# Modulation products moved from an MLP into the attention stage ahead of it, and one block border between stages instead of two

### Which function is being tuned?

```python
# layer 0
ada = (silu(cond) @ Wada.T + bada).reshape(Bs, 1, 6, C)
gamma1, gamma2, scale1, scale2, shift1, shift2 = [ada[:, :, i, :] for i in range(6)]
x = x + attn(_ln(x) * (scale1 + 1.0) + shift1) * gamma1
h = gelu_tanh((_ln(x) * (scale2 + 1.0) + shift2) @ Wfc1.T + bfc1)
x = x + (h @ Wfc2.T + bfc2) * gamma2
# layer 1: attention with a low-rank key and value and a sparse mask, on _ln(x) * (1 + scale) + shift
# layer 2: attention with rotary positions and a SwiGLU MLP, both on ada_rms(x)
# layer 3: eight small experts, a layer norm with scale and shift, an output projection
```

### Which lines change?

One border: semaphores of a stage live one stage longer and are cleared by SyncE at the start of the next block. The inverse root's first guess takes one VectorE operation instead of two. In cond, `x` is loaded in two transfers instead of four, the first modulation product stands ahead of the transposes, and GpSimd makes the halves of the rotary tables. In l0a, the products of l0m's three groups are computed near the end, the spread of gamma2 too. In l0m, the row copies and sums of the other two groups stand at its start.

```diff
+    def clear_past(self, sp):
+        for first, after in self.past.runs() if self.past else ():
+            sp.sem_clear(range(first, after))
+    def follow(self, scope):
+        if self.past:
+            self.past.sem_ctx.close()
+        self.past = scope
...
 def rsqrt_guess(v, y, x, a, it, magic=0x5F1FFFF9):
-    v.tensor_scalar(it, x.bitcast(I32), 1, None, ALU.logical_shift_right)
-    v.drain()
-    v.tensor_scalar(y.bitcast(I32), it, -1.0, float(magic), ALU.mult, ALU.add)
+    v.tensor_scalar(y.bitcast(I32), x.bitcast(I32), -0.5, float(magic), ALU.mult, ALU.add)
     v.drain()
...
@@ Norm.vector_rows (the bias of ScalarE's row, now behind the first row of VectorE)
-        else:
-            v.drain()
-            last = slice(n - 1, n)
-            v.scalar_tensor_tensor(R.rs4[:, 2, last], R.mv[:, last, 0], -1.0, R.rs4[:, 1, last], ALU.mult,
-                                   ALU.mult).then_inc(self.rs_done, 1)
+        v.drain()
...
+            if t == 0 and not self.rms:
+                last = slice(n - 1, n)
+                v.scalar_tensor_tensor(R.rs4[:, 2, last], R.mv[:, last, 0], -1.0, R.rs4[:, 1, last], ALU.mult,
+                                       ALU.mult).then_inc(self.rs_done, 1)
...
@@ condition
-                for t in range(NT):
-                    sp.dma_start(R.X[:, t, :], D["x"][t * P:(t + 1) * P, :]).then_inc(x_in[t], 16)
+                for i in range(2):
+                    sp.dma_start(R.X[:, 2 * i:2 * i + 2], D["x"][:, 2 * i:2 * i + 2]).then_inc(x_in[i], 16)
...
+                warm(14)
+                product(0)
                 for k in range(NK):
                     norm.tensor_turn(pe, k)
-                product(0)
                 product(1)
...
-                v.wait_ge(tab_act, 2)
-                v.tensor_copy(R.cos2[:, :, half:], R.cos2[:, :, 0:half])
-                v.tensor_scalar_mul(R.sin2[:, :, 0:half], R.sin2[:, :, half:], -1.0)
-        S.close()
+        R.follow(S)
...
@@ attention, SyncE
+                R.clear_past(sp)
...
+                    sp.dma_start(later_wmod[1], D["wmod"][LATER_GROUPS[1]]).then_inc(later_in[1], 16)
+                    sp.wait_ge(mod_mm, 3)
+                    sp.dma_start(later_wmod[0], D["wmod"][LATER_GROUPS[0]]).then_inc(later_in[0], 16)
+                    sp.wait_ge(xg_done, 1)
+                    sp.dma_start(bG[:], bcast_rows(D["gam_b"][1])).then_inc(g_in, 16)
+                    sp.wait_ge(st_later, 4 * (NG - 1))
+                    sp.dma_start(later_wmod[2], D["wmod"][LATER_GROUPS[2]]).then_inc(later_in[2], 16)
@@ attention, TensorE
+                    if is0 and n == WEIGH_AT[-1]:
+                        later_product(0, psS[0])
                     out_parts(n)
+                    if is0 and n == FINAL_AT[-1]:
+                        pe.wait_ge(mod_rows, 4)
+                        modulation_spread(pe, R.pick, rows, psS[1]).then_inc(mod_sum, 1)
+                        for x in (1, 2):
+                            pe.wait_ge(out_read, 2 + x)
+                            later_product(x, psA[x - 1])
...
-                for _ in () if is1 else range(13 if is0 else 5):
+                for _ in range(5 if is2 else 0):
                     pe.matmul(psT[0][:], R.identr[:], hTh[:, 0, :], start=True, stop=True)
@@ attention, ScalarE and VectorE
+                    if is0 and n - 1 == LAST_NORM_AT[-1]:
+                        act.wait_ge(mod_mm, 4)
+                        act.wait_ge(mod_sum, 3)
+                        act.activation(rows[:], psS[0][:], ACT.Copy).then_inc(mod_rows, 1)
...
+                if is0:
+                    v.wait_ge(mod_sum, 4)
+                    v.wait_ge(g_in, 16 * 3)
+                    v.tensor_tensor(bG[:], psS[1][:], bG[:], ALU.add)
...
@@ mlp, TensorE
-                norm.tensor_all(pe)
+                if not swiglu:
+                    norm.tensor_warm(pe, 4)
+                    for n in range(2):
+                        pe.wait_ge(mod_rows, n + 1)
+                        modulation_sums(pe, R.pick, rows[:, n], psM[n]).then_inc(mod_sum, 1)
+                    norm.tensor_warm(pe, 4)
+                else:
+                    norm.tensor_warm(pe, 14)
+                for k in range(NK):
+                    norm.tensor_turn(pe, k)
                 for s in range(NBLK):
                     up(s)
                     if s > 0:
                         down(s - 1)
-                    if not swiglu and s in (1, 3, 5):
-                        modulation(s // 2)
-                    if not swiglu and s in (2, 4, 6):
-                        sums(s // 2 - 1)
@@ mlp, ScalarE
+                for n in () if swiglu else range(2):
+                    act.activation(rows[:, n, :], psM[n][:], ACT.Copy).then_inc(mod_rows, 1)
                 norm.scalar_row(act)
...
-                    if not swiglu and s in (1, 3, 5):
-                        act.wait_ge(mod_mm, s // 2 + 1)
-                        if s > 1:
-                            act.wait_ge(mod_sum, s // 2)
-                        act.activation(rows[:], psM[0][:], ACT.Copy).then_inc(mod_rows, 1)
```

More of the change, by code:

```diff
@@ L56, in __init__ @@
         self.nc, self.ctx, self.tag, self.sems = nc, ctx, tag, []
+        self.sem_ctx, self.past = ExitStack(), None
     def sb(self, name, shape, dt=F32):
@@ L79, in sem @@
     def sem(self, name):
-        self.sems.append(self.ctx.enter_context(self.nc.semaphore(f"{self.tag}_{name}")))
+        self.sems.append(self.sem_ctx.enter_context(self.nc.semaphore(f"{self.tag}_{name}")))
         return self.sems[-1]
@@ L91, in _ @@
             def _(sp):
+                self.clear_past(sp)
                 for first, after in self.runs():
                     sp.sem_clear(range(first, after))
+        self.follow(None)
+        self.sem_ctx.close()
 def rsqrt_guess(v, y, x, a, it, magic=0x5F1FFFF9):
-    v.tensor_scalar(it, x.bitcast(I32), 1, None, ALU.logical_shift_right)
-    v.drain()
-    v.tensor_scalar(y.bitcast(I32), it, -1.0, float(magic), ALU.mult, ALU.add)
+    v.tensor_scalar(y.bitcast(I32), x.bitcast(I32), -0.5, float(magic), ALU.mult, ALU.add)
     v.drain()
@@ L233, in scalar_row, with tensor_warm @@
                        scale=R.rs4[:, 1, t:t + 1]).then_inc(self.xn_last, 1)
-    def tensor_warm(self, pe):
-        for _ in range(14 if self.rms else 12):
+    def tensor_warm(self, pe, times):
+        for _ in range(times):
             pe.matmul(self.banks[0][:], self.R.identr[:], self.R.hTh[:, 0, :], start=True, stop=True)
@@ L250, in tensor_all @@
     def tensor_all(self, pe):
-        self.tensor_warm(pe)
+        self.tensor_warm(pe, 12)
         for k in range(NK):
@@ L313, in condition @@
                                "mod_rows", "mod_sum"))
-        x_in = [S.sem(f"x_in{t}") for t in range(NT)]
+        x_in = [S.sem(f"x_in{i}") for i in range(2)]
         half = L2.D // 2
@@ L345, in _ @@
                                    base=0, pattern=[[-1, P]], channel_multiplier=1).then_inc(id_done, 1)
+                pool.wait_ge(tab_act, 2)
+                pool.tensor_copy(R.cos2[:, :, half:], R.cos2[:, :, 0:half])
+                pool.tensor_scalar_mul(R.sin2[:, :, 0:half], R.sin2[:, :, half:], -1.0)
             @block.scalar
@@ L379, in _, with warm @@
                 pe.wait_ge(c32_done, 1)
-                for _ in range(14):
-                    pe.matmul(pm[1][:, 0:256], R.ident[:], R.c32[:].rearrange("p i k c -> p (i k c)"), start=True, stop=True)
+                def warm(times):
+                    for _ in range(times):
+                        pe.matmul(pm[1][:, 0:256], R.ident[:], R.c32[:].rearrange("p i k c -> p (i k c)"), start=True,
+                                  stop=True)
+                warm(14)
+                product(0)
                 for k in range(NK):
                     norm.tensor_turn(pe, k)
-                product(0)
                 product(1)
@@ L388, in _ @@
                 sums(1)
-                for _ in range(5):
-                    pe.matmul(pm[1][:, 0:256], R.ident[:], R.c32[:].rearrange("p i k c -> p (i k c)"), start=True, stop=True)
+                warm(6)
             @block.vector
@@ L397, in _ @@
                 for t in range(NT):
-                    v.wait_ge(x_in[t], 16)
+                    v.wait_ge(x_in[t // 2], 16)
                     v.bn_stats(R.st6[:, t, :], R.X[:, t, :])
@@ L568, in attention @@
             qb = S.sb("qb", [P, C])
-            G, bG = S.sb("G", [P, C]), S.sb("bG", [P, C])
+            G, bG = S.sb("G", [P, C]), R.G1
             nrm = S.sb("nrm", [P, 4, 4 * 8])
@@ L586, in attention @@
             GROUPS = (NMOD, L0_SCALE2, L0_SHIFT2)
+            LATER_GROUPS = (NMOD + 1, L1_SCALE, L1_SHIFT)
+            later_wmod = [wmod[:, 0], S.room(R, "later_wmod", [P, NK, C], 48 * KB)[:],
+                          raw[:].rearrange("p t g w -> p (t g w)").rearrange("p (k c) -> p k c", k=NK)]
+            later_in = [S.sem(f"later_in{i}") for i in range(3)]
+            R.mod_ps = psA
```

(32 more changed lines are left out.)

### Where does the old version spend its time?

One profiled execution on the slowest core, in us unless ns is written; L12 is line 12 of the kernel. 1 busy time (PEld: TensorE's weight loads), 2 busy tenths in 40 slices (PEclk: granted clock), 3 DMA queues, 4 the chain that ended last, 5 costly groups with the idle time before them and its releaser, 6 DMA issues. The chain is left out here.

```text
span 561.5 us, 10619 instructions; the slowest of 8 cores (555.8 to 561.5 us)
## 1 busy us (share of the span) xinstructions
PE 507.0 (90%) x3749; PEld 415.6 (74%) x3749; DVE 349.2 (62%) x1048; ACT 310.9 (55%) x736; POOL 137.7 (25%) x141
## 2 busy tenths in 40 slices
PE   6797999999998899999988999899868989999896
PEld 5496878667776677777867867778647869999684
DVE  3686586688665624533276765765679557686564
ACT  1455987878850624334035879996457345554341
POOL 0002583654110113711311450000043001212050
PEclk9898999999998999999999999999979999999999
DMA  8693000240000994220050053000510076460000
GB/s 202 199 235 104 1 2 2 76 151 2 1 2 11 289 346 171 75 76 0 1 187 3 2 176 145 1 2 1 178 48 2 2 269 227 180 225 1 19 2 37
DMA packets 9892, 51.29 MB, mean 91 GB/s; under 512 B 2288, under 2 KB 3184, under 8 KB 5744
## 3 DMA queue, kind: packets, MB, share of 16 engines
q1 hardware_dynamic: 9552, 50.60, 26.6%
q10 hardware_dynamic: 288, 0.02, 0.0%
HBM read 50.09 MB, written 0.52 MB: 90 GB/s over the span
## 5 line engine op out<-in xcount | busy, mean ns | idle before, releaser
L1308 ACT ACTIVATE l0a_prob<-l0a_prob,l0a_nmin 128x512 f32<-128x512 f32 x64 | 46.0, 720 | 9.5 <-DVE l0a_nmin L1516 9.5
L1516 DVE CUSTOM_DVE_ANT_0 l0a_prob<-l0a_psS,l0a_mask 128x512 f32<-128x512 f32 x64 | 42.6, 685 | 1.7 <-issue 1.7
L2061 DVE TENSOR_TENSOR res_l0m_wl<-res_l0m_stage,res_l0m_wh 128x1024 fp32r<-128x1024 f32 x14 | 18.7, 1341 | 35.6 <-ACT res_l0m_wh L2023 35.6
L1105 PE MATMUL l0a_psT<-res_ident,l0a_prob 128*128 128x128 f32 x256 | 39.3, 276 | 0.5 <-ACT l0a_PT L1317 0.5
L2121 POOL TENSOR_TENSOR l0m_hidl<-l0m_hid,l0m_hidh 128x512 fp32r<-128x512 f32 x16 | 20.8, 1300 | 71.0 <-DVE l0m_hidh L2080 71.0
L1105 PEld LDWEIGHTS l0a_psT<-res_ident,l0a_prob 128*128 128x128 f32 x256 | 30.5, 141 | 7.7 <-issue 2.4
L1317 ACT ACTIVATE l0a_PT<-l0a_psT 128x512 f32<-128x512 f32 x48 | 28.4, 591 | 12.4 <-PE l0a_psT L1105 12.1
L1964 PE MATMUL l2m_psG<-res_hTh,res_l2m_wh 128*128 128x256 f32 x124 | 34.7, 280 | 0.0
L1964 PE MATMUL l2m_psG<-res_hTh,res_l2m_wl 128*128 128x256 f32 x124 | 34.6, 279 | 0.0
L1964 PE MATMUL l2m_psG<-res_hTl,res_l2m_wh 128*128 128x256 f32 x124 | 34.6, 279 | 0.0
L2023 ACT ACTIVATE res_l0m_wh<-res_l0m_stage 128x1024 fp32r<-128x1024 f32 x14 | 14.7, 1055 | 32.2 <-PE l0m_psY L1975 27.9
(11 more groups left out here) (507 smaller groups left out, 1582.8 us busy)
## 6 DMA issues: line engine op xcount, KB each, us to landing
res_l2m_stage<-in_l2m_w SPq DMA_DIRECT2D x8, 1536.0 KB, 6.6
res_l0m_stage<-in_l0m_w SPq DMA_DIRECT2D x8, 1024.0 KB, 6.3
l1a_wmod<-in_wmod SPq DMA_DIRECT2D x4, 1024.0 KB, 6.7
l0a_wmod<-in_wmod SPq DMA_DIRECT2D x3, 1024.0 KB, 5.8
l0m_wmod<-in_wmod SPq DMA_DIRECT2D x3, 1024.0 KB, 11.8
res_l_raw<-in_l_w SPq DMA_DIRECT2D x1, 3072.0 KB, 16.6
res_l_raw<-in_l1a_w SPq DMA_DIRECT2D x1, 2432.0 KB, 22.2
res_l_raw<-in_l2a_w SPq DMA_DIRECT2D x1, 2304.0 KB, 13.0
```

Of the source, the lines that this page charges most:

```text
L1105: mm = pe.transpose(psT[m % 2][:, c * P:(c + 1) * P], prob[:, m % NP, k0:k0 + P], R.ident[:])
L1308: act.activation(p, p, ACT.Exp, bias=nmin[:, n % NP:n % NP + 1], scale=-1.0, accum_out=ssum[:, n:n + 1]).then_inc(exp_done, 1)
L1516: v.tensor_tensor_reduce(prob[:, n % NP, 0:W], psS[n % NS][:, 0:W], other, -L.scale, BIG, ALU.add, ALU.min, nmin[:, n % NP:n % NP + 1]).th ...
L2061: v.tensor_tensor(wl[:, blk % 2, i, :], stage[:, blk % 2, i, :], f32(wh[:, blk % 2, i, :]), ALU.subtract).then_inc(w_lo, 1)
```

### What were the times without the change?

| what | value |
|---|---|
| time, median of 3 runs | 564.6 us (564.13 to 564.94) |
| the profiled execution's own time | 563.55 us |
| its span, slowest core | 561.5 us (cores 555.8 to 561.5) |
| busy share PE / DVE / ACT / POOL | 90% / 62% / 55% / 25% |
| l0m, from its first work to its last | 179.4 to 284.7 us |
| granted TensorE clock, mean of this core | 0.985 |

### What was expected?

TensorE was taken to bound the kernel inside l0m. Savings of 4.8, 0.4, 2.0, 1.3 and 1.5 us sum to 10.0, from 564.6 to 554.6 us; 555.0 was predicted to allow for new waits, range 551.0 to 560.0.

### Faster or slower?

New time over old: 0.9834, so faster.

The changed kernel takes 555.31 us (554.61 to 555.92, 4 runs), the kernel before 564.77 us beside it. The ratio is 0.9834 with a 95% interval of 0.9815 to 0.9853, so the kernel is 1.7% faster, and the predicted 555.0 us was met. The profiled execution took 554.92 us; its slowest core, core 6, spans 553.1 us.

What follows compares the result with a forecast made beforehand.

Steps and rivals of the forecast that it cites:

- What the groups cost in l0m: In l0m: three products, two sums and a spread leave TensorE, which is busy all of the time; saves 4.8 us.
- What they cost in their new place: Tail of l0a and start of l0m: TensorE waits or warms there, so nothing is counted for the moved work.
- new waits: At l0m's start: may take some gain back, so 555.0 us is taken instead of 554.6.
- the way to a slower end: l0m's start: without 13 warm matmuls the clock falls for two blocks, about 15 us more, 569 us; slower by over 0.2%: 0.04.
- The border into l0m: Border from l0a into l0m: products replace 13 warm matmuls and end slightly earlier, so VectorE waits less; saves 0.4 us.
- Borders: Between stages: one of two block borders goes, about 0.3 us each, six times; saves 2.0 us.
- Shorter chains: Shorter guess saves 0.17 us and a drain in five chains, moving the bias as much in three; 1.3 us.
- cond: In cond: one 1.4 us product leaves the chain behind the transposes if its weights landed; with table copies off VectorE, 1.5 us.

### Why was the prediction right, and where its terms were off?

**The main cause of the measured outcome is that three modulation groups left l0m, a stage in which TensorE never waits.** With the groups put back and all else as changed, l0m took 105.57 us instead of 100.86, while the four stages behind it kept their gains; with the move alone, on the kernel before, the time fell to 0.9914 (0.9879 to 0.9949) of it. That is about half of the 9.5 us. The other half comes in pieces of 0.3 to 0.9 us from all seven stages, where block borders, the chains of small VectorE operations at the stage starts and cond were shortened; how it divides among these is not settled.

- **What the groups cost in l0m.** I predicted 4.8 us, from the matmuls counted in windows with and without a group. Missed in size: l0m took 105.57 us with the groups between its blocks and 99.23 us with the groups left out, so they cost 6.3 us. The counts of the windows were wrong at their edges: of the 14 and 15 other matmuls that I subtracted in two stretches of 4 us, only 12 and 13 begin there. The timeline of the kernel before (start, us, engine, line, what) shows a product directly:

```profile
203.84 0.39 PE L1975 MATMUL l0m_psY<-res_l0m_wh,l0m_hidl 128*128 128x512 f32 x1
204.16 1.07 PE L141 MATMUL l0m_psM<-l0m_wmod,res_c 128*32 128x512 f32 x8
205.15 0.51 PE L1964 MATMUL l0m_psG<-res_hTh,res_l0m_wh 128*128 128x512 f32 x1
205.50 0.40 PE L1964 MATMUL l0m_psG<-res_hTl,res_l0m_wh 128*128 128x512 f32 x1
```

- From the matmul ahead of the product to the second one behind it pass 1.66 us, where two steps of 0.23 us would do: a product costs 1.2 us, and not 0.94. In the same way a set of sums costs 0.9 us, not 0.72, and the spread 0.9 us, not 0.5. Three products, two sets of sums and the spread make 6.2 us.
- **What they cost in their new place.** I predicted nothing, since TensorE waits or warms there, and added only 0.4 us for new waits. Missed: 100.86 - 99.23 = 1.6 us came back in l0m, by a fall of the clock at its start. That the net is 4.7 us, against the predicted 4.8, is luck: the two errors, 1.5 and 1.6 us, have opposite signs.
- **Why l0m's start got longer.** From the border to the first up-product it took 6.0 us on all eight cores before, and 7.0 to 8.6 us after. The windows of core 0, after, show the reason (stretch, length, busy time and instructions of PE, PEld, DVE, ACT and POOL, granted clock, DMA share, GB/s):

```profile
175.00:177.00 2.00, 2.00 (x16) 1.87 (x14) 1.38 (x9) 0.62 (x2) 0.00 (x0) 0.85 0.49 82
177.00:179.00 2.00, 2.00 (x8) 1.87 (x9) 1.66 (x5) 0.81 (x1) 0.00 (x0) 0.50 0.91 381
179.00:181.00 2.00, 2.00 (x9) 1.64 (x8) 0.00 (x0) 0.00 (x0) 0.00 (x0) 0.50 1.00 422
181.00:183.00 2.00, 2.00 (x11) 2.00 (x10) 1.09 (x3) 1.84 (x3) 0.00 (x0) 0.50 0.89 281
183.00:185.00 2.00, 1.83 (x9) 1.14 (x7) 1.82 (x5) 2.00 (x3) 0.00 (x0) 0.94 1.08 275
```

- The same stretch of the kernel before, core 0, with 12 warm matmuls at this place:

```profile
178.00:180.00 2.00, 1.95 (x9) 1.63 (x10) 1.40 (x11) 0.00 (x0) 0.00 (x0) 1.00 0.00 0
180.00:182.00 2.00, 1.55 (x7) 0.82 (x5) 1.78 (x7) 0.81 (x1) 0.00 (x0) 1.00 0.55 176
182.00:184.00 2.00, 1.87 (x15) 1.51 (x14) 0.66 (x2) 1.24 (x2) 0.00 (x0) 1.00 0.96 299
```

- And the changed kernel once more, core 0 of another execution, with the same matmuls at this place as in its first execution:

```profile
176.00:178.00 2.00, 1.99 (x14) 1.83 (x14) 1.40 (x10) 1.08 (x2) 0.00 (x0) 1.00 0.00 0
178.00:180.00 2.00, 2.00 (x14) 1.64 (x13) 1.77 (x7) 0.70 (x1) 0.00 (x0) 1.00 0.61 168
180.00:182.00 2.00, 1.86 (x16) 1.51 (x14) 0.60 (x2) 1.41 (x3) 0.00 (x0) 1.00 1.02 262
```

- Before, the clock is at its upper level (1.00 is 2.4 GHz) all through. After, it falls to the lower one (0.50 is 1.2 GHz) during or just behind the 16 one-column matmuls of the sums, and stays there for 6 to 7 us on six cores and for some 3 us on two. Matmuls then take longer: the four warm matmuls behind the sums took 2.05 us on this core, the four ahead of them 1.16 us, and the transposes 3.53 us instead of 2.66. In that other execution the same matmuls ran at 1.00 throughout, and the first up-product came 6.0 us after the border, as before the change; so it was on four of its eight cores. It is the fall of the clock that lengthens l0m's start, and not the moved matmuls themselves. Where the clock did not fall, l0m took 99.26 us on a core of the kernel with the old chain put back, and 99.60 us on a core of the one with two borders, close to the 99.23 us without the groups. What decides whether it falls is not shown: TensorE's idle time at the border was 1.2 us on core 0 in both executions of the changed kernel.
- The Trainium skill ("TensorE: Matmul & The Clock Gate", Part 1) says that the array's clock is gated by how busy the engine has lately been. The recorded busy time of this trace does not tell when it falls, since PE is busy for 2.00 of 2.00 us in the window in which it fell and in those at 0.50.
- So the way to a slower end that I named, a fall of the clock at l0m's start, did come, for some 3 to 7 us instead of two blocks. Against the 99.23 us without the groups it made l0m 0.6 to 1.8 us longer. The price of 15 us that I gave two blocks was not measured.
- **The border into l0m.** I predicted 0.4 us less wait behind the warm matmuls, and 0.3 us for the border. VectorE's wait at that border fell from 2.28 to 0.31 us, but 0.67 us of it is now its addition for gamma2, and the stages of l0a vary by more than a microsecond from core to core; the median of l0a fell by 0.9 us. In line with the sum, but not measured by itself.
- **Borders.** I predicted 2.0 us for six, and VectorE's wait fell from 0.63 to 0.30 us where it can be read alone. With two borders put back, l1a and l3 took 0.3 and 0.4 us more, as predicted; l2a took 1.4 us more and l2m 0.3 us less, which the borders do not explain. By the spans of cores with a mean clock of at least 0.965 some 3 us of the gain went. The price for all six is not settled.
- **Shorter chains.** I predicted 1.3 us over all. With the old chain put back, the four stages from l1a on took about 1.1 us more, and by the spans some 3 us of the gain went. With the 4.6 us that go without the move, these shares add up to more than the 9.5 us, so the spans are good to a microsecond at best. Of the right order, no better known.
- **cond.** I predicted 1.5 us, with a border and a chain on top of it; the stage won 0.74 us. Missed in size: between the end of the row statistics and the second bias the stage is 1.1 us shorter (medians of the cores), and that holds the product and the chain together. In these two executions the statistics, begun later with `x` in two transfers instead of four, also ended later, at 11.0 us instead of 10.5. But in four other executions with two transfers they ended at 10.4 to 10.8 us, and in another with four at 10.7, so a loss by the loads is not shown.

In sum, the move gave 4.7 us net where I had 4.8. All the rest, the border and chain of l0m included, came to 4.3 us of the 9.0 us by stages, where I had 5.2.

### What carries over to other kernels?

In a stage in which one engine is busy all of the time, price the work to be moved by the whole stage with and without it, or by the starts of the instructions around it, since windows of a few microseconds count matmuls at their edges that began outside. Work that goes to a place where the engine only warms its clock isn't sure to be free: here it replaced the warm matmuls, and on most cores the clock fell just ahead of the heavy work, which cost up to 1.8 of the 6.3 us. A border between blocks that all engines meet at was worth about 0.3 us where it could be read alone, so count how many there are before removing one.

### What did the runs show of the hardware that I had not expected?

The granted clock fell to 0.50 although TensorE was recorded as busy all of the time (2.00 of 2.00 us in each of four windows), while it ran 16 matmuls of one column each with warm matmuls on both sides of them. It fell early on six of the eight cores (first up-product 8.2 to 8.6 us after the border) and later on two (7.0 us), in one and the same execution. And the same matmuls do not always bring the fall: over the five traces of kernels with the moved sums it came on 31 of 40 cores, and on the other nine the clock stayed at 1.00. In the three traces of kernels with 12 warm matmuls at this place it came on none of 24.
